# A two-layer Perceiver on one core: in the second cross attention, the key projection is issued before the causal heads, and the heads are copied after values and keys

**Trace summary.** How to read it: one execution, slowest core, us unless ns; L and a number is a source line. 1 busy time by engine, 2 the same in 40 slices (tenths; PEclk the granted TensorE clock), 3 DMA queues, 4 the chain that set the end, 5 groups by cost and what they waited for, 6 DMA issues and landing times. The chain is left out here.

```text
span 1332.9 us, 31734 instructions
## 1 busy us (share of the span) xinstructions
PE 1220.1 (92%) x12658; PEld 893.0 (67%) x12658; DVE 944.9 (71%) x1529; ACT 857.5 (64%) x1373; POOL 674.0 (51%) x911
## 2 busy tenths in 40 slices
PE   6999999999999979997978999998889998988886
PEld 3677777677777765665536777676667676766654
DVE  3787887887787765774757777575856687756674
ACT  3777777777777744553645776677667676776331
POOL 1676675566665542320015455464745566755633
PEclk9999999999999989998999999999999999998998
DMA  4312312111233003003540022012010222000000
GB/s 162 102 57 94 96 57 78 57 57 57 74 95 126 3 10 111 1 1 112 180 121 33 33 65 79 9 36 62 33 55 33 65 65 65 34 2 1 5 9 20
DMA packets 32851, 78.44 MB, mean 59 GB/s; under 512 B 4417, under 2 KB 16449, under 8 KB 28481
## 3 DMA queue, kind: packets, MB, share of 16 engines
q1 hardware_dynamic: 32704, 76.42, 18.8%
HBM read 69.07 MB, written 7.34 MB: 57 GB/s over the span
## 5 line engine op out<-in xcount | busy, mean ns | idle before, releaser
L701 POOL TENSOR_TENSOR ca_fold<-ca_probT 128x512 f32<-128x512 f32 x128 | 164.2, 1282 | 215.7 <-ACT ca_probT L924 215.7
L933 ACT ACTIVATE ca_probT<-bank 128x512 f32<-128x512 f32 x256 | 140.1, 593 | 100.2 <-PE bank L830 98.7
L830 PE MATMUL bank<-ident,ca_prob 128*128 128x128 f32 x1024 | 146.8, 285 | 7.5 <-DVE ca_picked L1025 5.3
L807 PE MATMUL bank<-ca_q_blk,ca_kT 32*128 32x128 f32 x2048 | 149.1, 284 | 0.6 <-DVE ca_probT L1013 0.6
L799 PE MATMUL bank<-ca_kT,ca_q_blk 32*128 32x512 f32 x512 | 144.9, 642 | 4.2 <-POOL ca_q_blk L680 2.3
L924 ACT ACTIVATE ca_probT<-ca_probT 128x1024 f32<-128x1024 f32 x128 | 135.4, 1058 | 15.3 <-DVE ca_probT L1013 9.8
L743 PE MATMUL bank<-ca_ctxT,ca_wk 128*128 128x512 f32 x256 | 129.9, 607 | 9.0 <-DMA ca_bk<-in_L_xattn_bk 9.0
L759 PE MATMUL bank<-wv,ctxT 128*128 128x256 f32 x512 | 130.6, 384 | 0.9 <-ACT ca_probT L933 0.2
L830 PEld LDWEIGHTS bank<-ident,ca_prob 128*128 128x128 f32 x1024 | 111.7, 143 | 27.3 <-DVE ca_picked L1025 7.7
L845 PE MATMUL bank<-ca_probT,ca_v 128*32 128x128 f32 x4096 | 126.5, 276 | 1.3 <-ACT ca_v L906 1.3
L807 PEld LDWEIGHTS bank<-ca_q_blk,ca_kT 32*128 32x128 f32 x2048 | 124.6, 187 | 3.2 <-DVE ca_probT L1013 3.2
(11 more groups left out here) (324 smaller groups left out, 2556.7 us busy)
## 6 DMA issues: line engine op xcount, KB each, us to landing
ca_ctxT<-in_ctxT SPq DMA_DIRECT2D x16, 1024.0 KB, 5.3
ctxT<-in_ctxT SPq DMA_DIRECT2D x16, 1024.0 KB, 4.8
ca_mask_i<-in_mask SPq DMA_DIRECT2D x32, 256.0 KB, 6.3
ek_ctxT<-in_ctxT SPq DMA_DIRECT2D x12, 512.0 KB, 4.5
early_k<-ek_out SPq DMA_DIRECT2D x48, 128.0 KB, 2.0
ca_kT<-early_k SPq DMA_DIRECT2D x12, 512.0 KB, 5.7
ca_mask_col_i<-in_mask_keys SPq DMA_DIRECT2D x16, 256.0 KB, 6.6
lat<-in_x SPq DMA_DIRECT2D x1, 1024.0 KB, 4.7
```

Of the source, the lines that this page charges most:

```text
L701: pool.tensor_tensor(f[:, :, :], p[:, 0:4, :], p[:, 4:8, :], ALU.add).then_inc(self.fold_step, 1)
L807: mm = pe.matmul(self.core.bank[:, half, c * P:(c + 1) * P], self.kT[rows, b % 2, u, c * P:(c + 1) * P], self.q_blk[rows, b % 2, u, :, :], ...
L830: tr = pe.transpose(self.core.bank[:, x, n * P:(n + 1) * P], self.prob[:, s % 2, (4 * h + n) * P:(4 * h + n + 1) * P], self.core.ident[:, :])
L933: self.banks.free(act.activation(self.probT[:, n % 2, 4 * h:4 * h + 4, 2 * (s % 2) + 1, :], self.core.bank[:, x, :].rearrange("p (n q) -> ...
```

**Starting point.**

| what | before |
|---|---|
| median of 3 runs | 1333.65 us (1332.54 to 1334.47) |
| profiled execution: time, span | 1334.66 us, 1332.9 us |
| TensorE (PE) busy | 1220.1 us, 92% |
| VectorE (DVE) busy | 944.9 us, 71% |
| ScalarE (ACT) busy | 857.5 us, 64% |
| GpSimd (POOL) busy | 674.0 us, 51% |
| mean granted TensorE clock | 0.982 |
| from 704 to 1264 us: PE, DVE, ACT, POOL busy | 516.00, 391.68, 379.36, 318.98 us of 560.00 |

**Task.**

```
ctx: (16, 1024, 256)
k = ctx @ Wk.T + bk ; v = ctx @ Wv.T + bv ; q = layernorm(x) @ Wq.T + bq
x = x + softmax(q k^T / 4) v @ Wo.T + bo            # cross attention, 16 heads
x = x + scrambled(softmax(causal(Q K^T / 4)) V) @ W_O   # causal, per batch of 64 latents
x = x + fp4_linear(silu(fp4_linear(x, gate)) * fp4_linear(x, up), down)   # on layernorm(x)
```

**Patch.** On TensorE the causal heads are issued after the key projection of the same step. On ScalarE their two copies come after the copies of values and keys.

```diff
@@ second_layer, block.tensor @@
                 ca.spread_top(pe, s)
-                for t in tile_at(s, 8):
-                    sa.heads(pe, t)
                 for t in tile_at(s, 17):
                     ff.latent_transposes(pe, t)
...
                 if 8 <= s + 4 < STEPS and (s + 4) // 4 not in early.BATCHES:
                     ca.project_k(pe, s + 4)
+                for t in tile_at(s, 8):
+                    sa.heads(pe, t)
@@ second_layer, block.scalar @@
                 for t in tile_at(s, 7):
                     sa.exponentials(act, t)
-                for t in tile_at(s, 8):
-                    sa.take_heads(act, t)
                 for t in tile_at(s, 17):
                     ff.take_latents(act, t)
                 if s + 2 < STEPS:
                     ca.take_v(act, s + 2)
                 if 8 <= s + 4 < STEPS and (s + 4) // 4 not in early.BATCHES:
                     ca.take_k(act, s + 4)
+                for t in tile_at(s, 8):
+                    sa.take_heads(act, t)
```

**Outcome.** Run time stayed within half a per cent, down by 0.46%.

The changed kernel took 1327.62 us (median of 4 executions, 1325.59 to 1328.82), the kernel before 1333.38 us (4 executions, 1332.54 to 1334.47): a ratio of 0.9954, 95% interval 0.9938 to 0.9970. That is 5.8 us between the medians, twice the 2.9 us that were forecast, and outside the range. The single executions in it spread from 1326.29 to 1334.83 us for the changed kernel and from 1330.38 to 1335.31 us for the kernel before.

A forecast was written before the change was run, and what follows sets the result against it. TensorE, busy 516.0 of 560 us from 704 to 1264 us, was taken as the bound, so only its waits could be won: five times 0.45 us plus 0.66 us, 2.9 us in all, giving 1330.8 us (range 1328.8 to 1332.9).

The forecast's parts named there:

- the sign: Whole kernel: faster by over 0.2% (2.7 us) at 0.52, within 0.2% at 0.43, slower by over 0.2% at 0.05.
- TensorE sets the pace, so what follows shifts as a whole: From 704 to 1264 us only TensorE's waits can be won; output, VectorE's addition and next transposes should shift with TensorE.
- The wait of 1.22 us goes, and about 0.75 us of it comes back, since the product now gets the keys' bank and waits for their copy: Steps with heads and keys: keys start at 836.67 us, not 838.75; probabilities by values starts near 840.2 us, not 840.66.
- 0.45 us in each of five steps: Steps 18, 26, 34, 42, 58, with heads and keys: net wait won on TensorE, 2.25 us together.
- 0.66 us in step 50: Step without keys: product waits 1.28 us for the values' bank; their copy leaving the line behind the heads' copies wins 0.66 us.
- The sum, 2.9 us: All six steps with causal heads: 2.25 us from the five with keys plus 0.66 us from step 50.
- The rival that was named: Heads' copies behind keys' copies cost over 1.22 us in each of five steps, time near 1336.5 us; slower by over 0.2%: 0.05.

**Why the prediction had the sign right and the size wrong.**

The changed kernel was faster by 5.8 us in a first comparison and by 3.9 us in a second with more executions. Two traces without low clock in the stretch of the change differ there by 4.17 us, all of it waits of TensorE. The main cause of the gain: in the six steps with causal heads ScalarE copied the heads before the values, while the bank that TensorE wanted next held the values. The values' copy only had to wait in line, and TensorE with it. With nothing but the values' copy moved ahead of the heads' copies, and TensorE's order untouched, the kernel took 1329.93 us against 1333.87; the full change, measured beside it, took 1329.97. The wait ahead of the keys in step 18 fell from 1.22 to 0.51 us by that alone. The Trainium skill, "PSUM — Partial Sum Buffer", section "Engine vs sequencer instructions", states that the queues of ScalarE, VectorE and GpSimd are strictly first in, first out; by that rule a finished bank is freed no sooner than its place in ScalarE's list allows. The traces agree: in step 50 of the kernel before ScalarE idled 0.20 us in one trace and 1.14 us in another until the heads were filled, with the finished values behind them.

Point by point:

- "TensorE sets the pace, so what follows shifts as a whole": right. From one changed step to the next the difference between the traces stayed constant to 0.02 us, but for the clock.
- "The wait of 1.22 us goes, and about 0.75 us of it comes back, since the product now gets the keys' bank and waits for their copy": right. The new wait measured 0.76 us in step 18, and 3.0 us in the four steps where the product waited.
- "0.45 us in each of five steps": too small; this term of the sum was mis-sized. The steps gained 0.65, 0.71, 0.50, 0.71 and 0.71 us, 3.28 us instead of 2.25. The prediction let the keys start where the heads had started, 0.25 us after the transpose of the top, and take the 2.10 us to their copy that they took behind a wait. They started 0.16 us after it and took 2.00 us (835.82 to 837.82 us), with the first two weight loads beside the transpose (835.66 us); behind the old wait these loads stood at 838.75 us with the keys themselves. That this accounts for the 0.10 us is likely but was not tested apart. The old wait was also 1.28 us in the later steps, not 1.22. The Trainium skill, "TensorE: Matmul & The Clock Gate", section "Step-by-step: what each phase is for", says that weight loads are pulled ahead of matmuls in flight where row groups do not conflict or the load goes to a background buffer; the trace agrees in so far as two loads took 0.35 us beside the transpose.
- "0.66 us in step 50", the step without keys, whose product waited for the values' copy: too small as well. Without low clock nearby, step 50 went from 10.53 to 9.67 us, 0.86 us. The values' copy no longer had to wait for the heads to be filled, so its time in line was 0.20 us more than the 0.66 us of the heads' copies.
- The sum, 2.9 us: 4.17 us when read from the two traces without low clock in the stretch of the change. The rival that was named, over 1.22 us lost in each of five steps behind the copies of the keys, did not come about in the full change. With ScalarE's new order and TensorE's old one such a wait does come: 1.96 us for the heads' copy, and 1345.18 us in all, 11.3 us more than before; waits are an estimated 5.6 us of that, and the rest goes with lower granted clocks (0.976 to 0.978 in three of its four executions).
- The range, 1328.8 to 1332.9 us, with the clock put at nothing: too narrow for a first comparison of four executions with four, which gave 5.8 us, while 12 with 23 gave 3.9 us. The waits' 4.17 us would have put the time near 1329.5, inside the range; what carried the first median beyond it, to 1327.62, was not in the sum, and the only differences seen beside the waits were in the clock. One stretch at 1.2 GHz cost 1.54 us, about as much as half of the sum, and fell at step 49 in some traces of either kernel and not in others. In the first pair of traces, 1.9 us of the 5.9 came from behind step 63, the last of the cross attention, where the kernels do the same; there the tail took between 115.1 and 117.7 us in three traces of the changed kernel alone. The clock bears on the two comparisons as well. In the second, four of twelve executions of the changed kernel had a mean granted clock of 0.978 and took 1333.65 to 1334.83 us; the other eight had a median of 1329.45 us, 4.4 us below the kernel before. With only the values' copy moved ahead it was four of twelve again. None of 23 executions of the kernel before beside them, and none of the four of the changed kernel in the first comparison, had so low a clock.

So the change of the key projection's place on TensorE is not what wins. It is neither harmful nor needed, as long as ScalarE's list follows it: keys first then make the heads' copies the last of the three. What stays open is what decides, from execution to execution, whether the clock falls at step 49 and in the tail, and whether the new orders bring the executions at 0.978, which give the whole gain back. None of those was traced.

**What to carry to other kernels.**

When several results wait for one copying engine, put first the copy whose bank the producing engine wants next. Follow the rotation of the banks to find it, and do it again after the change, since reordering two producers also changes who gets which bank: moving only the copies brought 3.9 us, and moving them one place too far cost 11.3 us, low clock included. Look at the single executions too: four of twelve of the changed kernel were no faster than the kernel before. For differences below half a per cent, compare the kernels by a mark that both share, step by step, and set aside steps in which the granted clock differs.

**What the runs showed of the hardware.**

Stretches of low clock fell at the same work in some executions and not in others of one and the same kernel. In step 49 TensorE had been busy for 2.34 of 4 us in the traces of both kernels; after it the granted clock was 0.60 over 4 us in one trace of the changed kernel and 1.00 in another, and the step took 8.49 or 6.95 us. The Trainium skill, "TensorE: Matmul & The Clock Gate", section "What's actually happening", says that the point at which the clock rises at a kernel's start varies from run to run; no run here measured that, but in mid-kernel the stretches of low clock varied as told.

Such a stretch can also hide waits. Step 50 of the changed kernel took 9.13 us behind low clock and 9.67 us without it, because the other engines had caught up, so 0.54 of the 1.54 us came back at once. In the kernel before only 0.05 us came back (10.48 and 10.53 us): there ScalarE, though ahead, stood waiting for the heads. And a longer wait may cost more than itself: with the heads' copies last on ScalarE and TensorE's order as before, the clock fell behind 1.96 us of idle TensorE in two of the four steps that had it, and these lost 2.98 and 2.88 us instead of 1.26 and 1.25.
